# An eight-layer transformer on one core: the prologue reordered, with the first sequence's norms between the weight halves and the null keys loaded first

## The chip, the cores and the metric

One core of a Trainium2 chip runs one program. The metric is device time in microseconds (us), the median of the runs shown. The core has five engines with a queue of instructions each, executed in order: PE (matrix products), ACT (activations, copies), DVE (elementwise work, reductions), POOL (elementwise work), and SP, which here only issues DMA transfers. Engines wait for each other through semaphores: an instruction may wait until a counter has reached a value.

## The reference

The input is 16 sequences of 256 tokens with 128 features. Eight residual sublayers follow each other, each on the layer norm of what stands there. Only the first one is touched by the change:

```python
def _L0_attn_ref(x, gamma, w_q, w_kv, null_kv, q_scale, k_scale, w_out):
    xn = (x - mu) * rsqrt(var + LN_EPS) * gamma            # a second layer norm, inside
    q = (xn @ w_q)   -> 16 heads of 64
    k, v = split(xn @ w_kv) -> 16 heads of 64
    nkv = null_kv.reshape(16, 2, 2, 64)                    # 2 null keys and values a head
    k = concat([null keys, k]);  v = concat([null values, v])
    q = l2norm(q) * q_scale;  k = l2norm(k) * k_scale
    sim = q @ k * 8 + alibi distance, causal mask
    out = softmax(sim) @ v
    return out @ w_out
x = x + _L0_attn_ref(_layernorm(x), ...)
x = x + _L0_ffn_ref(_layernorm(x), ...)                    # and six more sublayers
```

## The kernel before

Stage 0 (class `Wide`, kind 0) is that first sublayer. A planner (`ticks`, line 97) sets the order by hand-written numbers: a tick is a step of the plan, and every engine walks through the same list of pieces. Sequence b starts at tick 16 b with a piece `prep` of several parts; its four units (four heads each) start at ticks 16 b + 8, + 12, + 16, + 20 and have 23 parts (line 142 to 153). A part is a few instructions on one or more engines.

What `prep` does, by part: 0, the statistics of the two 128-token tiles on DVE (`dve_stats`) and, on POOL, their reciprocal roots (`pool_rstd`, L2599 and L2601, a power by -0.5); 2, the first norm `z` on DVE (`dve_z`, L2607) and the statistics of it, 4, the second norm; `zT_at` = 6, PE transposes it (L2586), ACT copies it (L576), DVE makes the low half (L715): matrices are held as a high half `[:, 0]` and a low half `[:, 1]`, and a product is three matrix products of halves (`mm3`, L2578 to L2580). `sn_at` = 8: PE multiplies by the 32 *null-key columns* of `wA` (3072 to 3103), which give each query's product with the null keys before it is normed; ACT copies that (`sn`, L583), and DVE reads it in `dve_null` (L834), eight parts into each unit.

What a unit does: `qk`, PE makes q, then k (6 matrix products each), ACT squares and copies them (L596, L597), DVE sums the squares (L726), POOL takes the root (L912, 2.9 us) and scales (L917); `turn`, PE transposes (L2586), ACT makes the high halves QH and KH (L607), DVE the low ones; then row maxima `mx`, scores `st`, the product with the values `pv`, the output. The scores need two constants from memory, `KB` (the distances) and `on`, which pass through two staging buffers `stg[0]`, `stg[1]` of 256 KB: first three pieces of null values (`nvs`, worked up by DVE in `dve_nvs`, L810 to L817), then four of `KB` and `on` (copied by ACT in `act_kb`, L565). SP issues the load of a piece once the piece two places before it has been read from its buffer (`sp_stage`, L2630).

Ahead of stage 0 stands the prologue, the functions `pre_*`. SP issues all loads into one queue, in the order of `pre_sp`. The first sublayer's weights q, k, v (`a0_w`, six pieces of 512 columns) land in a scratch buffer `FW`; ACT copies the high halves (L2659), DVE (pieces 0, 1, 3, 4) and POOL (2, 5) subtract to get the low ones (`a0_low`, L2666). Then the null-key columns are made: DVE squares the null keys (L2682), PE sums over a head (L2709, bank `nk2`), DVE clips (L2684), POOL takes the power -0.5 (L2734), DVE scales (L2687 to L2696), PE multiplies by the transposed query weights `wqT` (L2714, bank `nq`), DVE writes both halves to `wA` (L2699, L2701).

`FW` lies in the memory in which stage 0's own tiles lie, so every engine but PE waits at the entry of stage 0 for the whole prologue; PE waits for the same before its first product with `wA`:

```python
def weights(self, port, name):            # L2541
    for sem, n in self.loaded[name]:
        port.wait_ge(sem, n)              # a0: all six low halves, and the wO load
    if name == "a0":
        port.wait_ge(*self.ps.read("nq")) # the null-key columns are written
def stage_free(self, port, s):            # L2547
    if s == 0:
        self.weights(port, "a0")
        port.wait_ge(self.masks_in, 2)
```

Of the kernel before, what the change touches and what calls it, by code (L numbers as in the profile page):

```python
# [127 lines left out]
class Wide:  # L128
# [9 lines left out]
    def __init__(self, K, s, kind, loads=(), behind=None):  # L138
        self.K, self.s, self.kind = K, s, kind
        self.causal = kind == 0  # L140
        if kind == 0:
            first, last, unit = 8, 9, 23
# [5 lines left out]
        self.zT_at, self.sn_at = (6, 8) if kind == 0 else (4, 99)  # L148
# [55 lines left out]
        K.end_scratch()  # L204
# [40 lines left out]
    def is_early(self, name, a, k):  # L245

        return self.kind == 2 and name == "prep" and a[0] < 2 and k in (0, 2, 4)
# [64 lines left out]
    def pe_prep(self, pe, b, k):  # L312
# [10 lines left out]
        if k == self.sn_at:  # L323
            ps = K.ps.take(pe, self.G, "sn", s, b)
            pe.wait_ge(*K.ps.read("zT", s, b))
            K.weights(pe, "a0")
            for i in range(2):
# [5 lines left out]
    def pe_unit(self, pe, b, u, k):  # L333
# [186 lines left out]
    def pe_out(self, pe, g, u):  # L520
# [3 lines left out]
        Y = [K.ps.take(pe, self.G, "Y", s, g, par) for par in range(2)]  # L524
        pe.wait_ge(*K.ps.read("pv", s, g))
# [159 lines left out]
    def dve_prep(self, dv, b, k):  # L685
# [4 lines left out]
        if self.kind == 2 and b == 0 and k == 3:  # L690
            dv.wait_ge(*K.ps.filled("bias"))
            e.tensor_copy(self.bias[:, :], K.ps.ap("bias")[:, 0:128]).then_inc(K.ps.out_of("bias"), 1)
        if k == 0:
# [1721 lines left out]
class Core:  # L2415


    def __init__(self, nc, ctx, t, out):
# [54 lines left out]
        self.FW = self.scratch("FW", [128, 10784], F32)  # L2473
        self.end_scratch()
        self.nk = self.FW[:, 9504:10784]
# [27 lines left out]
        self.loaded["a0"] = [(self.a0_lo_v, 4), (self.a0_lo_p, 2), (self.wo_in, 16)]  # L2503
# [21 lines left out]

    def end_scratch(self):
# [14 lines left out]
    def weights(self, port, name):  # L2541
        for sem, n in self.loaded[name]:
            port.wait_ge(sem, n)
        if name == "a0":
            port.wait_ge(*self.ps.read("nq"))

    def stage_free(self, port, s):  # L2547

        if s == 0:
            self.weights(port, "a0")  # L2550
            port.wait_ge(self.masks_in, 2)
        elif s == 6:
# [3 lines left out]
        else:  # L2556
# [80 lines left out]
    def pre_sp(self, sp):  # L2637
        t, FW, nk, e, c_in = self.t, self.FW, self.nk, sp.e, self.c_in
        e.dma_start(self.par[:, :], t["par"]).then_inc(self.par_in, 16)
        e.dma_start(self.ident[:, :], t["ident"]).then_inc(self.ident_in, 16)  # L2640
        e.dma_start(self.XR[:, 0:8, :], t["x"][:, 0:8, :]).then_inc(self.x_in[0], 16)
        for a in range(6):
            e.dma_start(FW[:, 4096 + 512 * a:4608 + 512 * a], t["a0_w"][:, 512 * a:512 * a + 512]).then_inc(
                self.a0_in[a], 16)
        e.dma_start(self.wO[:, :], t["a0_w"][:, 3072:4096]).then_inc(self.wo_in, 16)
        e.dma_start(FW[:, 640:1408], t["mk"]).then_inc(c_in["mkd"], 16)
# [5 lines left out]
        e.dma_start(nk[:, 0:16], t["nk"]).then_inc(c_in["nk"], 16)  # L2652
        e.dma_start(nk[:, 32:160], t["blk"]).then_inc(c_in["blk"], 16)
# [242 lines left out]
```

## Time and profile before

| | us |
|---|---|
| median of the runs shown (3) | 2607.7 |
| lowest and highest of them | 2597.29, 2611.27 |
| profiled execution, its own time | 2604.87 |
| its span, first to last instruction | 2603.1 |
| PE busy (matrix products) | 2382.6 (92%) |
| DVE, POOL, ACT busy | 1684.1, 1575.3, 1477.2 |
| mean granted clock of PE | 0.974 |

The span is the time between the first and the last instruction on the core; 1.77 us of the execution lie outside it. Busy shares are means over eight stages that have different limits. The change lies in the first 40 us, so what it does is read there: which wait ended last before the first products, and from where on PE runs without a gap. Times in the rows are us from the span's start.

### The profile page before, as it was taken

The page shows a single profiled execution, that of the slowest core. Times are in us where ns is not written, and L with a number is a line of the kernel's source. Part 1 is how long each engine was busy: PE and PEld are TensorE (multiplying, and loading weights), DVE is VectorE, ACT ScalarE, POOL GpSimd, SP SyncE. Part 2 cuts the span into 40 slices and gives each one's busy share as a digit, 9 for nine tenths or more (in the row PEclk, how much of TensorE's full clock was granted, in tenths as well). Part 3 has the DMA queues.
Part 4 walks back from the last instruction along what each step waited for, and adds up shares of the span by engine and source line. Part 5 has one row for each costly group of instructions (what it writes and reads, how often), then busy time and mean ns, then how long its engine had stood idle before and what let it go on. Part 6 is the DMA issues. An engine that isn't in the chain of part 4 may idle for free. (4 is left out here: it accounts for less than half of the span.)

```text
span 2603.1 us, 62284 instructions
## 1 busy us (share of the span) xinstructions
PE 2382.6 (92%) x23977; PEld 1851.5 (71%) x23977; DVE 1684.1 (65%) x4424; ACT 1477.2 (57%) x3068; POOL 1575.3 (61%) x2498
## 2 busy tenths in 40 slices
PE   3999999999999879988999999999999958788897
PEld 3888888888887546656777787777778747455555
DVE  4677777777675357774544467777777622577676
ACT  3666666666665457765444466666666523466665
POOL 4678777777785354443433267777777721666664
PEclk9999999999999979999999999999999979899999
DMA  5960000000000010000000000000000045000000
GB/s 201 328 209 2 2 2 2 2 2 2 2 2 2 1 45 2 2 2 12 21 1 1 3 2 6 6 6 4 6 6 5 5 124 184 17 10 8 8 4 33
DMA packets 23111, 83.10 MB, mean 32 GB/s; under 512 B 4097, under 2 KB 11010, under 8 KB 21794
## 3 DMA queue, kind: packets, MB, share of 16 engines
q1 hardware_dynamic: 19666, 71.90, 8.6%
q0 software_dynamic: 3152, 7.21, 0.9%
q8 instruction: 193, 3.16, 0.5%
q14 instruction: 100, 0.82, 0.1%
HBM read 71.89 MB, written 46.79 MB: 46 GB/s over the span
## 5 line engine op out<-in xcount | busy, mean ns | idle before, releaser
L891 POOL TENSOR_TENSOR XR<-XR,T 128x256 f32<-128x256 f32 x512 | 376.5, 735 | 152.9 <-DVE T L770 122.7
L645 ACT ACTIVATE P<-ps 128x384 f32<-128x384 f32 (+1 forms) x512 | 250.6, 541 | 180.0 <-PE ps L2583 178.6
L2583 PE MATMUL ps<-P,V 128*64 128x256 f32 (+3 forms) x4096 | 332.8, 346 | 9.9 <-DVE O L1377 7.9
L1361 DVE TENSOR_REDUCE bm<-ps 128x3 f32<-128x384 f32 x512 | 260.2, 550 | 110.5 <-PE ps L2583 109.5
L2583 PEld LDWEIGHTS ps<-P,V 128*64 128x64 f32 (+1 forms) x4096 | 185.7, 123 | 131.0 <-issue 34.3
L1296 ACT ACTIVATE P<-ps 128x768 f32<-128x768 f32 x256 | 207.7, 811 | 97.6 <-PE ps L2583 96.7
L781 DVE TENSOR_REDUCE sm<-ps 128x2 f32<-128x512 f32 (+1 forms) x256 | 130.8, 553 | 181.0 <-PE ps L2583 180.9
L1461 POOL TENSOR_SCALAR_AFFINE_SELECT P<-P 128x512 f32<-128x512 f32 x256 | 162.6, 635 | 119.2 <-ACT P L1296 116.5
L904 POOL TENSOR_TENSOR PS<-P 128x256 f32<-128x256 f32 x256 | 181.6, 735 | 70.5 <-ACT P L645 70.1
L2583 PE MATMUL ps<-mk,identb 128*128 128x256 bf16 (+1 forms) x1024 | 204.9, 293 | 14.4 <-DVE bm L1361 12.2
L912 POOL TENSOR_TENSOR ss<-ss,nhalf 128x16 f32<-128x16 f32 x64 | 187.7, 2933 | 5.3
L770 DVE TENSOR_TENSOR T<-ps,rs 128x512 f32<-128x512 f32 x256 | 163.9, 682 | 9.7 <-PE ps L2583 8.3
L2578 PE MATMUL ps<-wA,zT 128*128 128x256 f32 (+1 forms) x544 | 168.9, 311 | 1.3 <-issue 1.3
L2583 PE MATMUL ps<-QH,KH 64*128 64x256 f32 (+1 forms) x1024 | 163.1, 314 | 1.0 <-ACT MT L632 0.9
L757 DVE TENSOR_REDUCE nm<-ps 128x2 fp32r<-128x512 f32 x256 | 161.9, 676 | 2.6 <-PE ps L2583 2.6
L653 ACT ACTIVATE OT<-ps 128x512 f32<-128x512 f32 x128 | 76.5, 598 | 153.0 <-PE ps L2583 153.0
L2601 POOL TENSOR_TENSOR stat<-stat,nhalf 128x1 f32<-128x1 f32 x256 | 147.2, 575 | 21.3
L2579 PE MATMUL ps<-wA,zT 128*128 128x256 f32 (+1 forms) x544 | 154.1, 284 | 0.0
L1668 POOL TENSOR_TENSOR hr<-hf,hr 128x512 fp32r<-128x512 f32 x48 | 62.0, 1292 | 150.5 <-DVE hr L1657 138.5
L2580 PE MATMUL ps<-wA,zT 128*128 128x256 f32 (+1 forms) x544 | 153.0, 282 | 0.0
L2583 PE MATMUL ps<-QH,KL 64*128 64x256 f32 (+1 forms) x1024 | 144.9, 279 | 0.0
L2583 PE MATMUL ps<-MT,KB 64*128 64x256 f32 (+1 forms) x1024 | 144.7, 278 | 0.0
(309 smaller groups left out, 7007.3 us busy)
## 6 DMA issues: line engine op xcount, KB each, us to landing
rows_i<-in_zero SPq DMA_DIRECT2D x16, 1208.0 KB, 31.2
rows_o<-in_zero SPq DMA_DIRECT2D x16, 1208.0 KB, 80.6
w<-in_m_w SPq DMA_DIRECT2D x23, 578.0 KB, 4.0
zt<-rows_i SPq DMA_DIRECT2D x23, 128.0 KB, 3.3
rows_o<-yo POOLq DMA_DIRECT2D x23, 128.0 KB, 3.9
stg<-in_t_w SPq DMA_DIRECT2D x11, 256.0 KB, 2.7
XR<-in_x SPq DMA_DIRECT2D x4, 512.0 KB, 8.6
out<-XR SPq DMA_DIRECT2D x8, 256.0 KB, 2.0
```

The source lines that it names most:

```text
L645: e.activation(self.P[at % 6][:, :], K.ps.ap("st", s, g, h)[:, 0:self.w], ACT.Exp, bias=0.0, scale=1.0 if kind == 0 else 0.125).then_inc(K ...
L757: e.tensor_reduce(nm[:, :, 64 * par + n], ps[:, :].rearrange("p (t c) -> p t c", t=2), X, ALU.max, negate=True).then_inc(K.ps.out_of("mx", ...
L770: e.tensor_tensor(self.T[g % 2][:, par], K.ps.ap("Y", s, g, par)[:, :].rearrange("p (a t c) -> p a t c", a=2, t=2), r[:, par].unsqueeze(3) ...
L891: p = po.e.tensor_tensor(x, x, self.T[g % 2][:, par, pr], ALU.add)
L904: po.e.tensor_tensor(self.PS[g % 2][:, h, :], P[:, 0:256], P[:, 256:512], ALU.add).then_inc(self.halved, 1)
L912: d = po.step(e.tensor_tensor(ss[:, 32:48], ss[:, 16:32], K.nhalf[:, 0:16], ALU.pow))
L1296: e.activation(self.P[(2 * g + n) % 6][:, :, 0:384], K.ps.ap("st", s, g, n)[:, :, 0:384], ACT.Exp, bias=0.0, scale=self.scale).then_inc(K. ...
L1361: e.tensor_reduce(bm[:, h, :], K.ps.ap("mx", s, g, h)[:, 0:384].rearrange("p (a c) -> p a c", c=128), X, ALU.max, negate=True).then_inc(K. ...
L1461: e.affine_select(own, own, [[0, 4], [1, 128]], ALU.is_ge, 0.0, base=0, channel_multiplier=-1).then_inc(self.masked, 1)
L2578: self.te.matmul(o, L[0], R[0], start=start, stop=False)
L2579: self.te.matmul(o, L[1], R[0], start=False, stop=False)
L2583: return self.te.matmul(o, l, r, start=start, stop=True, skip_group_check=True)
```

## The change

Loads: the null keys `nk` (8 KB) and the block matrix `blk` (64 KB) are issued ahead of `x`, and `wqT` (512 KB) ahead of the last three quarters of `x`. `FW` is halved and lies beside stage 0's tiles, not under them, so that nobody waits for it to be free. The wait at the entry of stage 0 is gone. Each use now waits for what it needs: q and k for the low halves 0 to 3, v for 4 and 5 as well, the output for `wO`, the null-key product for its columns.

The first sequence's parts 0, 2, 4 are taken out of the plan and written into the prologue, between DVE's low halves 0 to 3; POOL does their roots first, then the null keys' power, then halves 4 and 5. DVE's casts of the identity and the masks and its null-key scaling stand behind `zT` (`mid_dve`, part 7 of the first `prep`), its null-key columns at part 12 (`late_dve`). In every sequence the null-key product `sn` moves from part 8 to part 12. No arithmetic is added or taken away.

```diff
-            first, last, unit = 8, 9, 23
+            first, last, unit = 8, 13, 23
...
-        self.zT_at, self.sn_at = (6, 8) if kind == 0 else (4, 99)
+        self.zT_at, self.sn_at = (6, 12) if kind == 0 else (4, 99)
...
-        K.end_scratch()
+        if kind == 0:
+            K.beside("FW", [128, 5120])
+        else:
+            K.end_scratch()
...
+        if self.kind == 0:
+            return name == "prep" and a[0] == 0 and k in (0, 2, 4)
...
             K.weights(pe, "a0")
+            if b == 0:
+                K.pre_pe_null(pe, self.G)
+                pe.wait_ge(*K.ps.read("nq"))
...
+            if kind == 0:
+                pe.wait_ge(K.a0_lo_p, 2)
...
+        pe.wait_ge(K.wo_in, 16 if self.kind == 0 else 32)
...
+        if self.kind == 0 and b == 0 and k == 7:
+            K.mid_dve(dv)
+        if self.kind == 0 and b == 0 and k == 12:
+            K.late_dve(dv)
...
-        self.FW = self.scratch("FW", [128, 10784], F32)
-        self.end_scratch()
-        self.nk = self.FW[:, 9504:10784]
...
-        self.loaded["a0"] = [(self.a0_lo_v, 4), (self.a0_lo_p, 2), (self.wo_in, 16)]
+        self.loaded["a0"] = [(self.a0_lo_v, 4)]
...
+    def beside(self, name, shape):
+
+        left = self.nc.sbuf_bytes_remaining
+        self.FW = self.scratch(name, shape, F32)
+        self.nk = self.FW[:, 3840:5120]
+        self.end_scratch()
+        self.left = left
...
-        if name == "a0":
-            port.wait_ge(*self.ps.read("nq"))
-        if s == 0:
-            self.weights(port, "a0")
-            port.wait_ge(self.masks_in, 2)
-        elif s == 6:
+        if s == 6:
             self.moe_done(port)
         elif s in (1, 5):
             port.wait_ge(*self.stages[s - 1].done(NSEQ - 1))
-        else:
+        elif s:
...
+        e.dma_start(nk[:, 0:16], t["nk"]).then_inc(c_in["nk"], 16)
+        e.dma_start(nk[:, 32:160], t["blk"]).then_inc(c_in["blk"], 16)
         e.dma_start(self.XR[:, 0:8, :], t["x"][:, 0:8, :]).then_inc(self.x_in[0], 16)
         for a in range(6):
-            e.dma_start(FW[:, 4096 + 512 * a:4608 + 512 * a], t["a0_w"][:, 512 * a:512 * a + 512]).then_inc(
...
-        e.dma_start(FW[:, 640:1408], t["mk"]).then_inc(c_in["mkd"], 16)
+        e.dma_start(FW[:, 3072:3840], t["mk"]).then_inc(c_in["mkd"], 16)
+        e.dma_start(nk[:, 256:1280], t["wqT"]).then_inc(c_in["wqT"], 16)
         for i in range(1, 4):
...
-        e.dma_start(nk[:, 0:16], t["nk"]).then_inc(c_in["nk"], 16)
-        e.dma_start(nk[:, 32:160], t["blk"]).then_inc(c_in["blk"], 16)
-        e.dma_start(nk[:, 256:1280], t["wqT"]).then_inc(c_in["wqT"], 16)
...
+        e, nk, first = dv.e, self.nk, self.stages[0]
+        dv.wait_ge(self.c_in["nk"], 16)
+        e.tensor_tensor(nk[:, 16:32], nk[:, 0:16], nk[:, 0:16], ALU.mult).then_inc(self.nk_sq, 1)
+        first.dve_prep(dv, 0, 0)
+        dv.wait_ge(*self.ps.filled("nk2"))
+        e.tensor_scalar(nk[:, 160:176], self.ps.ap("nk2")[:, 0:16], 1e-24, None, ALU.max, ALU.bypass).then_inc(
+            self.ps.out_of("nk2"), 1)
+        self.a0_low(dv, 0).then_inc(self.a0_lo_v, 1)
+        first.dve_prep(dv, 0, 2)
+        self.a0_low(dv, 1).then_inc(self.a0_lo_v, 1)
+        self.a0_low(dv, 2).then_inc(self.a0_lo_v, 1)
+        first.dve_prep(dv, 0, 4)
+        self.a0_low(dv, 3).then_inc(self.a0_lo_v, 1)
+        dv.wait_ge(self.par_in, 16)
+        e.tensor_scalar(self.qs8[:, :], self.pc("qs"), 8.0, None, ALU.mult, ALU.bypass).then_inc(self.qs8_in, 1)
+
+    def mid_dve(self, dv):
+
         e, FW, nk, c_in = dv.e, self.FW, self.nk, self.c_in
-        for a in range(6):
-            if a % 3 != 2:
-                self.a0_low(dv, a).then_inc(self.a0_lo_v, 1)
...
+        e.tensor_copy(self.mk[:, :, :].rearrange("p a b -> p (a b)"), FW[:, 3072:3840]).then_inc(self.masks_in, 1)
         dv.wait_ge(self.nk_pow, 1)
...
+
+    def late_dve(self, dv):
+
+        e = dv.e
         dv.wait_ge(*self.ps.filled("nq"))
         q = self.ps.ap("nq")[:, 0:32]
         d = dv.step(e.tensor_copy(self.wA[:, 0, 3072:3104], q))
         dv.after(d)
         e.tensor_tensor(self.wA[:, 1, 3072:3104], q, fv(self.wA[:, 0, 3072:3104]), ALU.subtract).then_inc(
             self.ps.out_of("nq"), 1)
+        e.tensor_scalar(self.om_r[:, :], self.pc("mu_r"), -1.0, 1.0, ALU.mult, ALU.add).then_inc(self.om_in, 1)
+        e.tensor_scalar(self.om_k[:, :], self.pc("mu_k"), -1.0, 1.0, ALU.mult, ALU.add).then_inc(self.om_in, 1)
...
-        ps = self.ps.take(pe, (1,), "nq")
+
+    def pre_pe_null(self, pe, ring):
+
+        nk = self.nk
+        ps = self.ps.take(pe, ring, "nq")
         pe.wait_ge(self.nk_unit, 2)
         pe.wait_ge(self.c_in["wqT"], 16)
...
-        for a in (2, 5):
-            self.a0_low(po, a).then_inc(self.a0_lo_p, 1)
+        for i in range(2):
+            self.pool_rstd(po, i)
+        for i in range(2, 4):
+            self.pool_rstd(po, i)
         po.wait_ge(*self.ps.read("nk2"))
         po.e.tensor_tensor(nk[:, 176:192], nk[:, 160:176], self.nhalf[:, 0:16], ALU.pow).then_inc(self.nk_pow, 1)
+        for a in (4, 5):
+            self.a0_low(po, a).then_inc(self.a0_lo_p, 1)
```

On DVE, at the start of the program: the piece before, from the low halves to the first statistics (`wA<-FW,wA` are the low halves, `FW<-` the null keys).

```order
L2666 TENSOR_TENSOR wA<-FW,wA 128x512 [waits a0_hi,a0_in4]
L2674 CAST identb<-ident 128x128 [waits id_in]
L2676 CAST mk<-FW 128x768 [waits mkd_in]
...
L2682 TENSOR_TENSOR FW<-FW 128x16 [waits nk_in]
L2684 TENSOR_SCALAR FW<-ps 128x16 [waits full0]
L2687 TENSOR_TENSOR FW<-FW 128x16 [waits nk_pow]
L2690 TENSOR_SCALAR FW<-FW,par,qs 128x16 [waits qs8_in,own_dve]
L2696 COPY FW<-FW 64x8x2 [waits nk_zero,own_dve]
...
L2699 CAST wA<-ps 128x32 [waits full1]
L2701 TENSOR_TENSOR wA<-ps,wA 128x32 [waits own_dve]
L2592 BN_STATS stat<-XR 128x6 [waits out1,masks_in,wo_in,x_in0,a0_lo_p,a0_lo_v]
```

And now, from the start to the first staged null values:

```order
L2686 TENSOR_TENSOR FW<-FW 128x16 [waits nk_in]
L2607 BN_STATS stat<-XR 128x6 [waits x_in0]
...
L2689 TENSOR_SCALAR FW<-ps 128x16 [waits full0]
L2681 TENSOR_TENSOR wA<-FW,wA 128x512 [waits a0_hi,a0_in0]
L2622 TENSOR_SCALAR z_0<-XR,stat 128x128 [waits rstd,mv] x2
...
L2681 TENSOR_TENSOR wA<-FW,wA 128x512 [waits a0_hi,a0_in1]
L2681 TENSOR_TENSOR wA<-FW,wA 128x512 [waits a0_hi,a0_in2]
L2622 TENSOR_SCALAR z_1<-z_0,stat 128x128 [waits rstd,mv] x2
L2681 TENSOR_TENSOR wA<-FW,wA 128x512 [waits a0_hi,a0_in3]
...
L730 SCALAR_TENSOR_TENSOR zT_0<-ps,par,zT_0 128x256 [waits z_hi0]
L2704 CAST identb<-ident 128x128 [waits id_in]
L2706 CAST mk<-FW 128x768 [waits mkd_in]
```

The first statistics stand second and wait for `x` alone; the low halves stand between the norms, and the rest of the null-key work is behind `zT`.

On PE, before: the null-key product with `wqT` (`ps<-FW 128x4`) stands ahead of the first transposes, and the 32-column product `sn` ahead of q and k.

```order
L2709 MATMUL ps<-FW 128x16 [waits blk_in,nk_sq]
L2714 MATMUL ps<-FW 128x4 [waits wqT_in,nk_unit]
...
L2586 MATMUL ps<-ident,z_1 128x128 [waits zs,id_in,out0]
L2586 MATMUL ps<-ident,z_1 128x128
L2578 MATMUL ps<-wA,zT_0 128x32 [waits a0_lo_p,a0_lo_v,wo_in,out0,out1]
L2579 MATMUL ps<-wA,zT_0 128x32
...
L2578 MATMUL ps<-wA,zT_0 128x256
```

Now the first unit's q and k (128x256) come first, the two null-key products behind them and ahead of the second unit's q and k.

```order
L2736 MATMUL ps<-FW 128x16 [waits blk_in,nk_sq]
L2601 MATMUL ps<-ident,z_1 128x128 [waits zs,id_in,out0]
...
L2593 MATMUL ps<-wA,zT_0 128x256 [waits a0_lo_v,out0]
...
L2745 MATMUL ps<-FW 128x4 [waits wqT_in,nk_unit]
L2745 MATMUL ps<-FW 128x4 x7
L2593 MATMUL ps<-wA,zT_0 128x32 [waits out4]
L2594 MATMUL ps<-wA,zT_0 128x32
...
L2593 MATMUL ps<-wA,zT_0 128x256
```

On SP, the end of the prologue's loads and the first staged piece, before:

```order
L2653 DMA FW<-in_blk 128x128
L2654 DMA FW<-in_wqT 128x1024
L2630 DMA stg<-in_nvs 96x512 [waits out1,wo_in,masks_in,a0_lo_p,a0_lo_v]
L2630 DMA stg<-in_nvs 96x512
L2630 DMA stg<-in_nvs 96x16 [waits nvs_in0]
L2630 DMA stg<-in_kb 128x512 [waits nvs_in0] x2
```

and now:

```order
L2666 DMA XR<-in_x 128x1024 x3
L2667 DMA wN<-in_wn 128x256
L2668 DMA gw<-in_gw 128x8
L2669 DMA cst<-in_cst 8x59
L2645 DMA stg<-in_nvs 96x512 x2
L2645 DMA stg<-in_nvs 96x16 [waits nvs_in0]
L2645 DMA stg<-in_kb 128x512 [waits nvs_in0] x2
```

The first two staged pieces wait for nothing; the third and those of `kb` wait as before.

## Rows read from the trace of the kernel before

**Rows 1.** Stretches of PE (start:end, length, busy us, granted clock, DMA share, GB/s)

```profile
64.00:74.00 10.00, 9.29 (x52) 0.50 1.01 326
...
100.00:790.00 690.00, 687.30 (x7999) 1.00 0.11 36
```

**Rows 2.** Stretches of all engines at the end of the loads (POOL stands last)

```profile
16.00:18.00 2.00, 0.00 (x0) 0.00 (x0) 0.00 (x0) 0.00 (x0) 0.00 (x0) 1.00 0.96 332
```

**Rows 3.** Loads as SP issues them (start, us in issue)

```profile
1.84 0.43 SPq L2641 DMA_DIRECT2D XR<-in_x  x1
...
9.89 0.36 SPq L2652 DMA_DIRECT2D FW<-in_nk  x1
...
10.76 0.43 SPq L2654 DMA_DIRECT2D FW<-in_wqT  x1
27.50 9.62 SPq L2630 DMA_DIRECT2D stg<-in_nvs  x3
```

**Rows 4.** From issue to landing, the tile XR

```profile
DMA to landing us min/median/max: 3.7/8.6/9.7
```

**Rows 5.** From issue to landing, two loads (the last figure)

```profile
FW<-in_wqT SPq DMA_DIRECT2D x1, 512.0 KB, 8.6
...
stg<-in_nvs SPq DMA_DIRECT2D x2, 192.0 KB, 2.6
```

**Rows 6.** Timeline, the chain of the prologue (start, us, engine, line)

```profile
18.24 0.18 DVE L2682 TENSOR_TENSOR FW<-FW 128x16 f32<-128x16 f32 x1 [3.84 <-DMA FW<-in_nk]
...
19.39 2.92 POOL L2734 TENSOR_TENSOR FW<-FW,nhalf 128x16 f32<-128x16 f32 x1 [5.73 <-DVE FW L2684]
...
22.89 0.37 DVE L2696 COPY FW<-FW 64x16 f32<-64x16 f32 x2
...
23.31 3.58 PE L2714 MATMUL ps<-FW 128*128 128x4 f32 x16 [4.21 <-DVE FW L2696]
...
27.64 0.29 DVE L2592 BATCH_NORM_STATS2 stat<-XR 128x6 f32<-128x128 f32 x1 [0.30 <-DVE wA L2701]
...
33.44 0.66 PE L2586 MATMUL ps<-ident,z 128*128 128x128 f32 x2 [6.55 <-DVE z L2607]
...
34.80 0.48 DVE L715 SCALAR_TENSOR_TENSOR zT<-ps,par,zT 128x256 fp32r<-128x256 f32 x1 [1.51 <-ACT zT L576]
```

**Rows 7.** Timeline, weight halves and casts

```profile
8.71 3.28 ACT L2659 ACTIVATE wA<-FW 128x512 fp32r<-128x512 f32 x5 [1.36 <-DMA FW<-in_a_w]
...
9.44 0.69 DVE L2666 TENSOR_TENSOR wA<-FW,wA 128x512 fp32r<-128x512 f32 x1 [1.29 <-ACT wA L2659]
...
12.13 1.53 POOL L2666 TENSOR_TENSOR wA<-FW,wA 128x512 fp32r<-128x512 f32 x1 [0.73 <-ACT wA L2659]
12.47 1.28 DVE L2674 CAST identb<-ident 128x128 bf16<-128x128 f32 x1
13.67 0.55 DVE L2676 CAST mk<-FW 128x768 bf16<-128x768 f32 x1
```

**Rows 8.** Timeline of DVE, from the first null values to the last sum

```profile
35.20 0.41 DVE L810 CAST nvs<-stg 96x512 fp32r<-96x512 f32 x1
...
40.73 0.69 DVE L726 TENSOR_REDUCE ss<-sqr 128x8 f32<-128x512 f32 x1 [0.54 <-ACT raw L597]
```

**Rows 9.** Timeline of ACT, from the last staged constant to KH

```profile
46.88 0.31 ACT L565 ACTIVATE on<-stg 128x128 fp32r<-128x128 f32 x1 [0.85 <-DMA stg<-in_kb]
...
49.57 0.72 ACT L607 ACTIVATE KH<-ps,par 128x512 fp32r<-128x512 f32 x1
```

**Rows 10.** Timeline of PE, the last of the first four q and k

```profile
40.87 0.28 PE L2580 MATMUL ps<-wA,zT 128*128 128x256 f32 x1
```

**Rows 11.** The copy of the null-key product and its reader (ns min/median/max)

```profile
L834 DVE TENSOR_TENSOR sm<-sn,ss x126: 152/159/716, 51.1 to 799.1; 128x8 f32<-128x8 f32 x126
L583 ACT ACTIVATE sn<-ps x16: 223/224/224, 36.9 to 748.6; 128x64 f32<-128x64 f32 x16
```

**Rows 12.** Waits of PE from 110 to 790 us (in all, times, longest)

```profile
PE ps L2586 <- POOL pn L928: 0.5, 1, 0.5
```

More of the change, by code:

```diff
@@ L2640, in pre_sp @@
         e.dma_start(self.ident[:, :], t["ident"]).then_inc(self.ident_in, 16)
+        e.dma_start(nk[:, 0:16], t["nk"]).then_inc(c_in["nk"], 16)
+        e.dma_start(nk[:, 32:160], t["blk"]).then_inc(c_in["blk"], 16)
         e.dma_start(self.XR[:, 0:8, :], t["x"][:, 0:8, :]).then_inc(self.x_in[0], 16)
         for a in range(6):
-            e.dma_start(FW[:, 4096 + 512 * a:4608 + 512 * a], t["a0_w"][:, 512 * a:512 * a + 512]).then_inc(
+            e.dma_start(FW[:, 512 * a:512 * a + 512], t["a0_w"][:, 512 * a:512 * a + 512]).then_inc(
                 self.a0_in[a], 16)
         e.dma_start(self.wO[:, :], t["a0_w"][:, 3072:4096]).then_inc(self.wo_in, 16)
-        e.dma_start(FW[:, 640:1408], t["mk"]).then_inc(c_in["mkd"], 16)
+        e.dma_start(FW[:, 3072:3840], t["mk"]).then_inc(c_in["mkd"], 16)
+        e.dma_start(nk[:, 256:1280], t["wqT"]).then_inc(c_in["wqT"], 16)
         for i in range(1, 4):
@@ L2658, in pre_act @@
             ac.wait_ge(self.a0_in[a], 16)
-            ac.e.activation(self.wA[:, 0, 512 * a:512 * a + 512], self.FW[:, 4096 + 512 * a:4608 + 512 * a],
+            ac.e.activation(self.wA[:, 0, 512 * a:512 * a + 512], self.FW[:, 512 * a:512 * a + 512],
                             ACT.Copy).then_inc(self.a0_hi, 1)
     def a0_low(self, port, a):
-        c, src = slice(512 * a, 512 * a + 512), self.FW[:, 4096 + 512 * a:4608 + 512 * a]
+        c, src = slice(512 * a, 512 * a + 512), self.FW[:, 512 * a:512 * a + 512]
         port.wait_ge(self.a0_in[a], 16)
@@ L2675, in pre_dve @@
         dv.wait_ge(c_in["mkd"], 16)
-        e.tensor_copy(self.mk[:, :, :].rearrange("p a b -> p (a b)"), FW[:, 640:1408]).then_inc(self.masks_in, 1)
-        dv.wait_ge(self.par_in, 16)
-        e.tensor_scalar(self.qs8[:, :], self.pc("qs"), 8.0, None, ALU.mult, ALU.bypass).then_inc(self.qs8_in, 1)
-        e.tensor_scalar(self.om_r[:, :], self.pc("mu_r"), -1.0, 1.0, ALU.mult, ALU.add).then_inc(self.om_in, 1)
-        e.tensor_scalar(self.om_k[:, :], self.pc("mu_k"), -1.0, 1.0, ALU.mult, ALU.add).then_inc(self.om_in, 1)
-        dv.wait_ge(c_in["nk"], 16)
-        e.tensor_tensor(nk[:, 16:32], nk[:, 0:16], nk[:, 0:16], ALU.mult).then_inc(self.nk_sq, 1)
-        dv.wait_ge(*self.ps.filled("nk2"))
-        e.tensor_scalar(nk[:, 160:176], self.ps.ap("nk2")[:, 0:16], 1e-24, None, ALU.max, ALU.bypass).then_inc(
-            self.ps.out_of("nk2"), 1)
+        e.tensor_copy(self.mk[:, :, :].rearrange("p a b -> p (a b)"), FW[:, 3072:3840]).then_inc(self.masks_in, 1)
         dv.wait_ge(self.nk_pow, 1)
```

## Prediction

> **What bounds the kernel now.** I read three views: the stretches of PE, to see where it is full; then the timeline of the first 50 us, to see what it waits for before that; then the loads. From 100 to 790 us PE is busy 687.3 of 690 us at the full clock, and it is busy 9.29 of the 10 us from 64 on [rows 1]. So stage 0 is bound by PE, and what the prologue can give is the start of that full stretch, shifted as a whole: nothing that is saved ahead of it is worth more or less than the shift.
>
> What holds that start is a chain. The null keys are nearly last in the load queue and land at 18.24; the power on POOL ends at 22.31, the product with `wqT` runs from 23.31 to 26.89, the columns are written, and only then, at 27.64, may the first statistics begin, although `x` landed 3.7 us after its issue at 1.84 [rows 3, 4, 6]. From the statistics to the first transposes it is 5.80 us (27.64 to 33.44), and the low half of `zT` ends at 35.28 [rows 6]. DVE then works up the null values from 35.20 [rows 8]. They lie in their buffers since about 30 (issued at 27.50, 2.6 us to landing) [rows 3, 5]. Behind them follow, each waiting for the one before, the loads of `KB`, its copies on ACT, and `on`, which ends at 47.19; the squares of the second unit and QH, KH stand behind `on` in ACT's queue, and KH ends at 50.29, when the first scores can run [rows 9]. From the null values' start to the end of `on` it is 11.99 us, to KH 15.09.
>
> **The change part by part.**
>
> The chain to `zT`. `nk` and `blk` now go ahead of `x`: their two issues take 0.87 us (9.89 to 10.76) [rows 3], so `x` lands at 1.84 + 0.87 + 3.7 = 6.4. The statistics start there instead of at 27.64. Between them and the transposes come three low halves on DVE, 0.69 us each, two of which must also wait for ACT's high halves (the last of these ends at 11.99 now, so about 12.9) [rows 7]. They stand where DVE waits for POOL's roots, so I count one of them, 0.7, on the path: transposes at 6.4 + 5.8 + 0.7 = 12.9, `zT` ready 1.84 later (33.44 to 35.28) at 14.7. That is 20.6 us earlier than now.
>
> The middle piece. Behind `zT` DVE makes the two casts and the null keys' scaling before it may touch the null values. The roots end ahead of the transposes, at about 12.2, the power behind them, 2.92, at 15.1. Casts 0.3 (estimated: the identity has a sixth of the masks' columns) and 0.55, scaling 0.95 (22.31 to 23.26) [rows 6, 7]: DVE is free for the null values at 14.7 + 1.8 = 16.5 (the power is 0.95 before that, so it is not last).
>
> A cast can be held. The identity's cast took 1.28 us while POOL ran a low half from 12.13 to 13.66, and the masks' cast, six times as wide, 0.55 us with POOL idle [rows 7]. POOL now does the power and two low halves (up to 1.53 each) until 15.1 + 3.1 = 18.2, just beside these casts. If the two casts and the last copies each wait for POOL's current instruction, DVE is free at about 18.6. The Trainium skill says it so ("GPSIMD Engine Reference", section 8, Key points): GpSimd shares its SBUF interfaces with VectorE, and they contend where VectorE has two SBUF inputs or a two-port mode. By that rule the piece ends at 18.6, by the bare durations at 16.5; both lie before what comes next, so the rule caps a larger gain and leaves the sum as it is.
>
> The null values. Nothing waits at the stage's entry any more, so SP issues the first two staged pieces right behind the last load, at about 11.2. But they go into the same queue behind all of `x`. Now `wqT`, the last load, lands at 10.76 + 8.6 = 19.36 [rows 3, 5]. The queue is full until then: the DMA engines are busy 0.96 of the time from 16 to 18 us, at 332 GB/s [rows 2]. The order of the loads changes, their bytes do not. To 19.36 I add the first piece, 192 KB at 332 GB/s, 0.59, and the later start of the large loads, 0.87 less 0.22 for the 72 KB that go meanwhile, 0.65: the null values land at 20.6. This is the last of the three that DVE waits for, and so the new start of the chain. Bounds: 19.4 if neither addition counts; 22.6 if a piece issued at 11.6 takes the longest landing of `x`, 9.7 [rows 4], and shares the queue with its neighbour and the delay above (1.3).
>
> From there the old chain runs, shifted: third piece, `KB`, `on` at 20.6 + 11.99 = 32.6. Here one thing is put in: ACT's copy of `sn`, 0.22 us [rows 11], now stands behind `on`. The gain at KH is 35.20 - 20.6 - 0.2 = **14.4 us**, between 12.4 and 15.6 by the bounds.
>
> What is late next, on PE. The product with `wqT`, 3.58 us [rows 6], stands behind the first unit's q and k (from 14.7, some 2.4 us) and ends between 20.7 and 22.2. `sn` behind it waits for DVE's `late_dve`, which stands behind the null values and both sums of squares: 41.42 - 35.20 = 6.22 after their start, plus 0.4 for the columns [rows 8]. Now PE does `sn` and four groups of q and k, 30 products, from 35.28 to 41.15, 5.87 us [rows 6, 10]; `sn` and the second unit's q are 12 of them, 2.4 us. ACT finds that q 9.0 us after the null values' start and looks for it at 12.2: 3.2 us of cover. If that is gone, each us is lost one for one.
>
> Removed at no price: the wait for `wO` and for the low halves 4 and 5 (done by 18.2, wanted by v a dozen parts later). Added: no instruction. `om_r`, `om_k` move to a DVE that waits for `on`.
>
> `sn` in the other 15 sequences. It moves four parts later, and its reader stays. The reader's 126 records, two a unit, lie from 51.1 to 799.1, so a unit lasts 748 / 63 = 11.9 us; today the reader comes two units behind `sn`, then one [rows 11]. No wait of the reader is shown and PE waits once, 0.5 us, for what is made from it [rows 12]. Six products change places on a full PE: 0, within 3 us either way.
>
> **Sum.** The profiled execution took 2604.87 us, 2603.1 of it span. Less 14.4: 2590.5. The median of the runs shown, 2607.7, lies 2.8 above that execution, which would give 2593.3. I take 2592, between the two. The forecast's own range is 2586 to 2598, since three runs of before already spread over 14 us.
>
> **Rivals.**
>
> *A larger gain, 2586.* From 64 to 74 us PE's granted clock is 0.50, 1.2 instead of 2.4 GHz, and it is busy 9.29 us there, after a stretch with gaps [rows 1]. If PE's earlier, closer work leaves the clock up at that place, half of it, 4.6 us, goes too: 2604.87 - 14.4 - 4.6 = 2585.9. Against it: the gaps ahead of 64 us come from POOL's roots, and these move with the chain, so the same gaps return. The null values landing as soon as DVE is free, at 16.5, would give 35.2 - 16.5 - 0.2 = 18.5 and much the same time, 2586.4; the full queue speaks against that.
>
> *A smaller gain, 2595.* The second unit's q comes late: `sn` waits for `late_dve`, or the null values land at 22.6 and the casts are held as well, and 3 us more than the cover are lost. Gain 10, 2594.9. For it: PE, DVE and POOL now pass the null keys to and fro in the middle of the first unit, with 3.2 us of cover only. Against it: the cover stands at either end of the bounds, since both sides move with the null values.
>
> *Slower.* `sn` four parts later stalls every sequence. It decides once the copy of `sn` slips by more than a unit, 11.9 us, past its place; break-even is 14.4 / 15 = 1.0 us a sequence. If PE then waits as long as one root on POOL, 2.92 us [rows 6], behind which the null keys' probabilities would stand, it is 15 x 2.92 = 43.8: 2604.87 - 14.4 + 43.8 = 2634. The reader shows no wait today and half its lead remains, so I hold it unlikely.
>
> **How the numbers follow.** Forecast 0.58, larger 0.14, smaller 0.22, slower 0.06. About 0.5%, 13.0 us, is what a measurement of this kernel can tell from no change. The forecast's 14.4 lies little above it: I give two thirds of it, 0.39, to faster, the rest, 0.19, to no change. Larger is faster but for 0.01; of smaller, 0.03 is faster by luck of the runs. Faster 0.55, same 0.39, slower 0.06. The range that leaves out 2 in 10 reaches 5 us below the larger gain and 9 above the smaller, about as far as the lowest run of before lies from the highest: 2581 to 2604.
>
> **What would show it.** First transposes near 12.9 and `zT` near 14.7; the null values' first cast waiting for its load and starting at 20.6; `on` ending near 32.6; KH near 36; PE full from about 50 instead of 64.7, with a half-clock stretch at its head; units of 11.9 us as now. The forecast is wrong if the null values' cast starts without a wait for its load, if ACT waits for PE between `on` and the second unit's squares, or if the units grow longer.

## The result and the profile after

The changed kernel takes **2589.42 us** (median of 6 runs, 2584.71 to 2596.31), the kernel before 2607.48 (6 runs, 2597.29 to 2611.27): a ratio of **0.9942, 95% interval 0.9924 to 0.9961**, so 15.1 us less (10.2 to 19.8). The two medians by themselves lie 18.1 us apart, which is inside that interval. A second set of runs of the same kernel gave 0.9941 (0.9922 to 0.9961). The forecast was 2592 in 2581 to 2604, from a gain of 14.4.

The profiled execution took 2596.31 us, the longest of its six; its span, 2594.7, is 8.4 us under that of before. That difference is not the gain: in stage 0 the kernel is 16 to 17 us ahead, and this execution loses half of that again in later stages (experiment 1).

PE by stretches in the changed kernel, as [rows 1] (start:end, length, busy us, granted clock, DMA share, GB/s):

```profile
51.50:55.50 4.00, 3.46 (x19) 0.57 1.02 300
55.50:60.00 4.50, 4.50 (x56) 1.00 1.01 337
84.00:774.00 690.00, 687.60 (x8025) 1.00 0.11 37
```

PE is as full as it was, 687.60 of 690 us. Its stretch at half the clock, which took the 10 us from 64 to 74 before, lies within 51.5 to 55.5 here. The chain ahead of it, on DVE, answers to [rows 6 to 8] (start, us, engine, line; in brackets the idle time before and who ended it):

```profile
7.08 0.29 DVE L2607 BATCH_NORM_STATS2 stat<-XR 128x6 f32<-128x128 f32 x1 [3.20 <-DMA XR<-in_x]
...
15.09 0.48 DVE L730 SCALAR_TENSOR_TENSOR zT<-ps,par,zT 128x256 fp32r<-128x256 f32 x1 [0.69 <-ACT zT L587]
15.49 0.22 DVE L2704 CAST identb<-ident 128x128 bf16<-128x128 f32 x1
...
16.26 1.19 DVE L2708 TENSOR_TENSOR FW<-FW 128x16 f32<-128x16 f32 x1
17.48 1.74 DVE L2711 TENSOR_SCALAR FW<-FW,par,qs 128x16 f32<-128x16 f32 x1
19.25 0.37 DVE L2717 COPY FW<-FW 64x16 f32<-64x16 f32 x2
21.38 0.42 DVE L825 CAST nvs<-stg 96x512 fp32r<-96x512 f32 x1 [1.75 <-DMA stg<-in_nvs]
...
26.77 0.18 DVE L2724 CAST wA<-ps 128x32 fp32r<-128x32 f32 x1
```

Statistics start at 7.08 instead of 27.64, and the null values' first cast at 21.38 instead of 35.20. It waits 1.75 us for its load and for nothing else. That load is issued early and lands late, as SP's timeline and the loads' table (last figure: median us from issue to landing) show; against [rows 3, 5], 2.6 us have become 9.7:

```profile
11.62 11.69 SPq L2645 DMA_DIRECT2D stg<-in_nvs  x3
```

```profile
stg<-in_nvs SPq DMA_DIRECT2D x2, 192.0 KB, 9.7
```

POOL's two weight halves (`wA<-FW,wA`) stand at the time of the two long small steps on DVE (16.26 and 17.48); PE's timeline follows, then ACT's, as [rows 9]:

```profile
13.25 2.97 POOL L2767 TENSOR_TENSOR FW<-FW,nhalf 128x16 f32<-128x16 f32 x1
...
16.13 2.52 POOL L2681 TENSOR_TENSOR wA<-FW,wA 128x512 fp32r<-128x512 f32 x2
```

```profile
13.88 0.66 PE L2601 MATMUL ps<-ident,z 128*128 128x128 f32 x2 [8.64 <-DVE z L2622]
...
19.68 3.57 PE L2745 MATMUL ps<-FW 128*128 128x4 f32 x16 [1.13 <-DVE FW L2717]
27.23 0.39 PE L2593 MATMUL ps<-wA,zT 128*128 128x32 f32 x1 [3.98 <-DVE wA L2726]
...
50.87 0.63 PE L2601 MATMUL ps<-ident,raw 128*128 128x128 f32 x4 [2.50 <-POOL raw L932]
```

```profile
32.94 0.31 ACT L576 ACTIVATE on<-stg 128x128 fp32r<-128x128 f32 x1 [0.30 <-DMA stg<-in_kb]
33.16 0.21 ACT L594 ACTIVATE sn<-ps 128x64 f32<-128x64 f32 x1
33.26 0.59 ACT L607 ACTIVATE sqr<-ps 128x512 f32<-128x512 f32 x1
...
35.74 0.73 ACT L618 ACTIVATE KH<-ps,par 128x512 fp32r<-128x512 f32 x1
```

KH ends at 36.47 instead of 50.29, **13.8 us earlier**, and the third unit's transposes, which stand at the head of the half-clock stretch, start 13.8 earlier too: at 50.87 above, and in before at

```profile
64.71 1.09 PE L2586 MATMUL ps<-ident,raw 128*128 128x128 f32 x4 [2.51 <-POOL raw L917]
```

Later the shift (how much earlier an instruction starts than the same one in before) is read at the roots of the squares on POOL, one for each unit. At the ninth (132.25 in before, 115.49 here) it is 16.8, 2.9 more than at those transposes. The shorter half-clock stretch can account for it: 10 us at half the clock before, by the mean clock of 0.57 some 3.5 here, and 6.5 us at half the clock cost at most 3.2 (an estimate from these rows). Another stretch at half the clock, from 38 to 45 here, costs nothing that shows: the shift is 13.8 on either side of it.

### The profile page after: what moved, and what is told of

It reads as the page before. It is cut to its first block and busy times, and to the rows that moved or that the text cites. A ratio compares the mean times of both kernels' runs of the same rounds, so it can differ in the third digit from the quotient of the medians.

```text
span 2594.7 us, 62276 instructions
## 1 busy us (share of the span) xinstructions
PE 2388.0 (92%) x23977; PEld 1854.6 (71%) x23977; DVE 1684.9 (65%) x4424; ACT 1477.3 (57%) x3068; POOL 1575.1 (61%) x2498
```

## The experiments

One table first, from the traces (one profiled execution of each) and the times. "Cast" is the start of the first null-value cast, "head" how much earlier than 50.29 KH ends, "ninth" the shift of the ninth root against 132.25.

| kernel | cast | KH ends | cast to KH | head | ninth | median us | ratio (95%) |
|---|---|---|---|---|---|---|---|
| before | 35.20 | 50.29 | 15.09 | 0 | 0 | 2607.48 | 1 |
| changed | 21.38 | 36.47 | 15.09 | 13.8 | 16.8 | 2589.42 | 0.9942 (0.9924-0.9961) |
| after_again | 21.18 | 36.22 | 15.04 | 14.1 | 16.3 | 2590.24 | 0.9941 (0.9922-0.9961) |
| x_late | 19.18 | 34.26 | 15.08 | 16.0 | 19.4 | 2585.40 | 0.9937 (0.9920-0.9953) |
| halves_late | 20.76 | 35.95 | 15.19 | 14.3 | 16.7 | 2585.09 | 0.9932 (0.9915-0.9949) |
| both | 16.60 | 31.74 | 15.14 | 18.6 | 22.0 | 2580.65 | 0.9915 (0.9898-0.9932) |
| dose | 23.40 | 38.39 | 14.99 | 11.9 | 14.6 | 2588.69 | 0.9949 (0.9933-0.9965) |
| nk_late | 23.30 | 38.49 | 15.19 | 11.8 | 14.7 | 2587.23 | 0.9939 (0.9925-0.9953) |
| before_loads | 31.89 | 46.84 | 14.95 | 3.5 | 4.0 | 2602.51 | 0.9986 (0.9975-0.9997) |
| sn_back | 21.27 | 36.46 | 15.19 | 13.8 | 16.3 | 2592.11 | 0.9955 (0.9941-0.9969) |
| sn_back_2 | 21.23 | 36.41 | 15.18 | 13.9 | 16.4 | 2592.87 | 0.9957 (0.9941-0.9973) |
| kb_first | 18.04 | 30.90 | 12.86 | 19.4 | 22.7 | 2580.83 | 0.9919 (0.9904-0.9934) |
| spin_one | 16.87 | 32.22 | 15.35 | 18.1 | 22.4 | 2581.19 | 0.9907 (0.9888-0.9925) |
| spin_kb | 17.93 | 31.25 | 13.32 | 19.0 | 23.4 | 2579.96 | 0.9902 (0.9883-0.9921) |

Ratios go by the runs of before made beside each (medians 2602.23 to 2607.48); medians of different sets compare to a few us only.

**1. The changed kernel again (after_again)**, no edit.

> The changed kernel once more, unchanged, on the chip of the two runs beside it. Theory (what its first profile lost behind the first stage, 18.8 us ahead of the kernel before at 800 us and 8 at the end, lies in half-clock stretches that fall otherwise in each execution): KH of unit 0 ends at 36 to 36.5 and the shift at 132 us is 16.5 to 17 again; behind 1100 us the shift is another one than in the first profile, 11 to 18; time 2585 to 2592, ratio 0.993 to 0.995. Rival (the loss behind 1100 us is the change's own): the shift falls by 10 us there again and the time is 2594 or more.

The span is 2586.8, 16.3 under before, and behind 1100 us next to nothing is lost: the shift at the last root of squares (800 us in before) is 18.6, at 1100 us 17.6, at the first root of a later stage on POOL (`ds`, 1547 us) 17.2. In the first profile it was 18.8, 17.5 and then 11.5. At the ninth root it is 16.3, a little under the 16.5 that was expected. PE from 1100 to 1560 us in before, the first profile and the second (columns as above):

```profile
1100.00:1560.00 460.00, 427.73 (x3091) 0.99 0.02 6
```

```profile
1100.00:1560.00 460.00, 430.65 (x3035) 0.97 0.02 6
```

```profile
1100.00:1560.00 460.00, 429.49 (x3085) 0.99 0.02 6
```

and two stretches of it in the first profile, then in the second:

```profile
1145.00:1165.00 20.00, 17.38 (x179) 0.77 0.00 1
1195.00:1210.00 15.00, 13.40 (x51) 0.89 0.00 1
```

```profile
1145.00:1165.00 20.00, 16.03 (x200) 1.00 0.00 1
1195.00:1210.00 15.00, 14.82 (x64) 1.00 0.00 1
```

The same code at the same times ran below full clock in one execution and at full clock in the other. On these two stretches the first profile's shift falls from 17.2 to 13.0; its other losses (1.5 near 1450, 3 between 2100 and 2230 us of before) were not taken apart one by one. The rival, a loss of the change's own, falls. The other kernels' profiles agree: from 1100 to 1547 us x_late, halves_late, dose and spin_kb lose at most 0.4 us, while before_loads, which keeps the wait at the entry, loses 3.3.

**2. Which wait sets the start (x_late, halves_late, both, dose).** x_late moves loads on SP, halves_late two operations:

```diff
+            K.late_sp(sp)       # stage 0's SP, behind the last K.sp_stage of kb0
...
+    def late_sp(self, sp):      # takes these loads, and wN, gw, cst, out of pre_sp
+        t, e = self.t, sp.e
         for i in range(1, 4):
             e.dma_start(self.XR[:, 8 * i:8 * i + 8, :], ...)
```

```diff
-        for a in (4, 5):        # pre_pool
-            self.a0_low(po, a).then_inc(self.a0_lo_p, 1)
...
+        for a in (4, 5):        # late_dve, behind om_k
+            self.a0_low(dv, a).then_inc(self.a0_lo_p, 1)
```

> The changed kernel, with the loads of the second to fourth quarter of x (three of 512 KB), of the next stage's weights and of two small tables issued behind the null values' and the key biases' loads instead of ahead of them. Theory (the start of the first sequence hangs on when the null values land, 21.38 us in the profile of the changed kernel): they now land near 16.2, half a us behind wqT (issued 7.68, landing 7.9 later), and the first cast starts when VectorE's middle piece ends, at 19.6; the casts, KB, on and the first keys come 1.7 us earlier (KH ends at 34.7 instead of 36.47) and so does the end. Against the kernel before about -17 us, where the change alone gave about -15. Rival (the squares and their sums, not the null values, set the start): the first cast moves, KH ends at 36.5 as it did, time as the changed kernel's.

> The changed kernel, with the last two low halves of the first weights (two of 128x512) taken from GpSimd at 16.13 and given to VectorE behind the two one-column terms at 27.2, where it has nothing to do until 34.4. Theory: VectorE's two small null-key steps beside those GpSimd halves (1.19 and 1.74 us in the profile of the changed kernel, 0.17 and 0.29 in that of the kernel before) come back to 0.17 and 0.29, the middle piece ends near 17.1 instead of 19.6; but the null values land at 21.38 all the same, so KH ends at 36.5 and the time is the changed kernel's (0, within 1 us). Rival (the middle piece, through nq, is what the start hangs on): KH ends 2.5 us earlier, time -2.5 against the changed kernel.

> The two edits together: x's later quarters loaded behind the null values and key biases, and the two low halves on VectorE at its idle time. Theory: the null values have landed near 16.2 and the middle piece ends near 17.1, so the first cast starts at 17.1 instead of 21.38, KH ends near 32.2 instead of 36.47, and the time is 4.3 us less than the changed kernel's, about -19 to -20 against the kernel before: more than the two edits' separate gains (1.7 and 0) together. Rival (TensorE's head, where its first products and the null keys' product stand in a row, is next within 2 us): KH ends at 34.5 or later, -2 at most.

DVE in x_late (no wait for a load any more), halves_late and both:

```profile
17.01 1.74 DVE L2715 TENSOR_SCALAR FW<-FW,par,qs 128x16 f32<-128x16 f32 x1
...
19.18 0.42 DVE L825 CAST nvs<-stg 96x512 fp32r<-96x512 f32 x1
```

```profile
15.66 0.18 DVE L2708 TENSOR_TENSOR FW<-FW 128x16 f32<-128x16 f32 x1
15.88 0.29 DVE L2711 TENSOR_SCALAR FW<-FW,par,qs 128x16 f32<-128x16 f32 x1
...
20.76 0.42 DVE L825 CAST nvs<-stg 96x512 fp32r<-96x512 f32 x1 [4.18 <-DMA stg<-in_nvs]
```

```profile
15.75 0.29 DVE L2715 TENSOR_SCALAR FW<-FW,par,qs 128x16 f32<-128x16 f32 x1
...
16.60 0.42 DVE L825 CAST nvs<-stg 96x512 fp32r<-96x512 f32 x1
```

Two things hold DVE's first cast: the load, and the middle piece of DVE's work (casts and null-key scaling, between `zT` and the null values). With the load early, the cast goes as soon as the middle piece ends. With POOL's halves away, the two small steps are 0.18 and 0.29 us again (from 1.19 and 1.74), and DVE just waits longer, 4.18, for the load. With both away the cast starts at 16.60. The theory holds in each trace (KH expected at 34.7, 36.5, 32.2; found at 34.26, 35.95, 31.74; the 0.5 of halves_late goes with a load that landed 0.6 earlier). The rivals fall. In time none of the three stands clear of the changed kernel, since the intervals overlap; against before, both gives 0.9915, near 22 us, where 19 to 20 were expected.

The dose moves one zero fill ahead of the null values:

```diff
+            sp.e.dma_start(K.rows_in[0:2416, :].rearrange(...), K.t["zero"]).then_inc(K.blank, 16)
             for n, (a, b) in enumerate(((0, 512), (512, 1024), (1024, 1040))):   # the null values
```

> The changed kernel, with one of the 32 zero fills of 1208 KB, which stand behind all the head's loads, issued ahead of the null values instead. The fills run at 330 GB/s between 60 and 100 us, 3.7 us each. Theory: the null values land 3.7 us later, first cast at 25.0 instead of 21.38, KH ends at 40.1 instead of 36.47, time +3.7 against the changed kernel (about -11 against the kernel before). Rival (the start hangs on something that does not pass through the queue): the first cast moves, KH and the time do not.

DVE in dose:

```profile
23.40 0.42 DVE L825 CAST nvs<-stg 96x512 fp32r<-96x512 f32 x1 [4.21 <-DMA stg<-in_nvs]
```

The cast waits for its load and moved by 2.0 us, not 3.7, and KH by 1.9: the tie holds, the size was wrong. The 192 KB do not wait for the whole 1208 KB ahead of them; how the two share the queue was not pursued. The time, 0.9949, cannot be told from the changed kernel's.

**3. The wait or the loads (nk_late, before_loads).** nk_late is the changed kernel with the three null-key loads last and their steps behind `zT`; POOL's two weight halves stand ahead of the null keys' power there. before_loads is the kernel before with the three loads early:

```diff
-        e.dma_start(nk[:, 0:16], t["nk"]) ...      # nk_late: out here, with blk, and wqT behind mk,
+        e.dma_start(nk[:, 0:16], t["nk"]) ...      # and in behind cst; before_loads: the reverse, in before
```

> The changed kernel, with the null keys, the block matrix and wqT loaded last as in the kernel before, and the null keys' square, sum and clamp moved behind the first sequence's zT on VectorE, TensorE and GpSimd (no wait of all engines at the stage's head). Theory (most of the gain is the removed wait, the early loads give only the last part): the null keys land near 18.2 as in the kernel before; square, sum, clamp, root and the two copies take to 23.3, which holds the null values' casts at 23.3 instead of 21.38; KH ends at 38.4 instead of 36.5, time +1.9 against the changed kernel (about -13 against the kernel before). Rival (the early loads carry the gain): KH ends at 46 or later, time -4 or less against the kernel before.

> The kernel before, with the null keys and the block matrix loaded ahead of x, and wqT ahead of x's later quarters; all waits stay. Theory: VectorE comes to the null keys at 14.4 us, behind its other head work, instead of 18.24, when they landed; everything behind them in the chain to the first statistics is 3.8 us earlier: statistics at 23.8 instead of 27.64, KH of unit 0 ends at 46.5 instead of 50.3, time -3.8 against the kernel before. Rival (the early loads carry the gain): KH ends near 37, time -14. Rival (the loads are nothing by themselves): 0.

DVE in nk_late, then in before_loads:

```profile
18.13 0.18 DVE L2705 TENSOR_TENSOR FW<-FW 128x16 f32<-128x16 f32 x1 [2.21 <-DMA FW<-in_nk]
...
23.30 0.42 DVE L827 CAST nvs<-stg 96x512 fp32r<-96x512 f32 x1
```

```profile
24.32 0.29 DVE L2592 BATCH_NORM_STATS2 stat<-XR 128x6 f32<-128x128 f32 x1 [0.30 <-DVE wA L2701]
```

The null keys landed at 18.13 in nk_late and the cast started at 23.30, KH ended at 38.49: the numbers expected, and 11.8 us of the gain at KH remain without the early loads. Early loads alone give 3.5 us at KH and 0.9986 in time, 3.6 us (0.8 to 6.5). So the early loads give 2 to 3.5 of the 13.8 us, and the rest of the change 10 to 12. That rest is the removed wait together with the first sequence's norms and the null-key product in their new places; how much of it the removed wait gives alone was not tried. The 1.9 us of nk_late don't show in its median.

**4. `sn` four parts later (sn_back, sn_back_2).**

```diff
-                items.append((16 * b, 0, "prep", (b,), last))
+                items.append((16 * b, 0, "prep", (b,), 9 if kind == 0 and b else last))
+        self.sn_of = lambda b: 12 if b == 0 or kind else 8
...
-        if k == self.sn_at:                 # pe_prep and act_prep
+        if k == (self.sn_of(b) if self.kind == 0 else 99):
```

> The changed kernel, with the null-key scores of the 15 later sequences put back from step 12 to step 8 of their preparation (the first sequence keeps step 12). Theory (the gain is made ahead of the first keys, and the later half us of each sequence lies beside other work wherever it stands): KH of unit 0 ends at 36 to 36.5 us as in the changed kernel; the second sequence's six products stand in TensorE's half-clock stretch at 51 to 55 us again, so the first steady point (unit 0's product with V, 62.54) comes up to 0.7 later; the 15 sequences change by 0 (within 0.2 us each); time within 3 us of the changed kernel's, about -14 to -17 against the kernel before. Rival 1 (the move is worth 1 us a sequence or more): 5 us and more slower or faster than the changed kernel. Rival 2 (the move is what shortens the last sequence's idle time on TensorE and the half-clock after it, the 2.2 us that the changed kernel and its four relatives gain between 749 and 800 us of the kernel before): +2 us, and that shift is back.

> The kernel with step 8 for the null-key scores of the 15 later sequences, once more, unchanged. In its first profile the last sequence of stage 0 had a half-clock stretch (granted clock 0.76 from 751.5 to 758.5) as the kernel before has, and the shift of the last root against the ninth was -0.7 us, where the changed kernel's two profiles have +2.0 and +2.4. Theory (that stretch falls as it falls in an execution, since the kernel before with early loads alone has the old step 8 and no such stretch, +2.3): it can be away here, the shift is then +1.5 to +2.5, the time 2587 to 2591. Rival (the old step 8 behind the new head always gives it): the stretch is there again, the shift -1 to 0, the time 2590 to 2593.

The first profile had the half-clock stretch of before at the last sequence, the second, of the same code, had not, nor had before_loads with its old order. PE by stretches in before, sn_back, sn_back_2, before_loads, each at the last sequence:

```profile
768.00:775.00 7.00, 6.15 (x51) 0.76 0.01 2
```

```profile
751.50:758.50 7.00, 5.29 (x35) 0.76 0.01 2
```

```profile
751.50:758.50 7.00, 6.45 (x68) 1.00 0.01 2
```

```profile
763.00:770.00 7.00, 5.84 (x61) 1.00 0.01 2
```

So rival 2 falls, and in stage 0 the move is worth nothing that the second profile shows: the shift at its last root is 18.7, as in the changed kernel's 18.8 and 18.6. But both time sets lie at 0.9955 and 0.9957, some 3 us behind the changed kernel's two, and sn_back_2's median, 2592.87, lies where the rival put it and not the theory; the intervals overlap. Whether the move gives these 3 us, and where, stays open.

**5. What is late next (kb_first, spin_one, spin_kb).** kb_first is both, with the null values loaded to places of their own, 384 KB in one load to tile T and the last 6 KB to `FW`, so that `KB` passes the staging buffers first. The spins put products whose results are overwritten into waits of PE, spin_one into one wait of both, spin_kb into three of kb_first:

```diff
-            n += self.nvs_at                      # kb_first, dve_nvs
-            s = K.stg[n % 2]
-            K.staged(dv, n)
+            s = K.FW[:, 5120:5136] if n == 2 else self.nvs_raw()[:, a:b]
+            dv.wait_ge(self.nvs_ld, 32)
...
+                if (g, n) == (2, 0):              # spin_one, pe_unit, ahead of the wait for unitq
+                    K.spin(pe, ps, 18)            # products of identb and mk, 128x256, into the same bank
```

> The kernel with both edits of the run before it (x's later quarters loaded late, two low halves on VectorE later), and the null values in one load to a place of their own, so that the key biases are the first to go through the two staging buffers, beside the null values and not behind them. Theory (with the null values landed early, the key biases' four loads through two buffers, 22.5 to 28.5 us there, hold ScalarE and with it the second half of the head): the key biases and on are done by 26, ScalarE goes from there to the second unit's squares as its products end, KH of unit 0 ends near 29.3 instead of 31.7, time -2.4 against that kernel, -24 against the kernel before. Rival (VectorE's null-value casts and TensorE's row of products hold KH by themselves): KH ends at 31 or later, time within 1 us of that kernel's.

> The kernel with x's later quarters loaded late and two low halves on VectorE later, with 18 products of 128x256 bf16 of the identity and a mask put in TensorE's wait of 2.5 us (43.6 to 46.15) ahead of the third unit's transposes; their results are overwritten by these transposes. Theory (the half-clock stretch at 46 to 49.3 follows that idle wait): the granted clock stays at full there, some 3.3 us of products take half as long, so everything behind comes 1.5 us earlier, time about -1.5 against that kernel. Rival (the clock falls there whatever TensorE does in the wait): granted clock 0.5 at 46 to 48 as before, time 0 or slightly longer.

> The kernel with the null values in a place of their own, with products like these in three of TensorE's waits of the head: 20 ahead of the null-key scores (20.2 to 23.9), 14 ahead of the first unit's masks and scores, 18 ahead of the third unit's transposes. Theory (each of the three half-clock stretches of that head, 22 to 29, 35 to 39 and 46 to 49, follows such a wait): the clock stays at full through the second unit's products, KH of unit 0 ends at 29.5 instead of 30.9, unit 2's stretch saves 1.5 more, together about -3 against that kernel, near -27 against the kernel before. Rival (the added products delay the true ones as much as the clock gives): KH ends at 30.9 or later, time within 1 us.

In kb_first `on` ends at 25.25 instead of 28.52, but KH only 0.84 earlier. DVE's first cast starts 1.4 us later than in both, since it waits for both loads there and the one of 6 KB came last; and ACT then waits for PE. The rival is nearer. DVE, then ACT there:

```profile
18.04 0.42 DVE L828 CAST nvs<-T 96x512 fp32r<-96x512 f32 x1 [1.19 <-DMA FW<-in_nvs]
```


```profile
24.94 0.31 ACT L576 ACTIVATE on<-stg 128x128 fp32r<-128x128 f32 x1 [1.14 <-DMA stg<-in_kb]
...
26.85 0.60 ACT L607 ACTIVATE sqr<-ps 128x512 f32<-128x512 f32 x1 [1.24 <-PE ps L2598]
...
30.21 0.69 ACT L618 ACTIVATE KH<-ps,par 128x512 fp32r<-128x512 f32 x1 [0.17 <-PE ps L2604]
```

PE in both, then in spin_one, where the wait ahead of the third unit's transposes is filled:

```profile
46.15 1.09 PE L2602 MATMUL ps<-ident,raw 128*128 128x128 f32 x4 [2.51 <-POOL raw L932]
```

```profile
46.00:48.00 2.00, 1.85 (x9) 0.50 0.99 309
48.00:50.00 2.00, 2.00 (x14) 0.71 1.01 309
```

```profile
43.95 2.13 PE L2761 MATMUL ps<-mk,identb 128*128 128x256 bf16 x18
```

```profile
46.00:48.00 2.00, 0.95 (x7) 1.00 1.05 329
48.00:50.00 2.00, 1.99 (x18) 1.00 0.97 309
```

The clock stays at 2.4 GHz with the wait filled. So it does in spin_kb, and in each of the other twelve profiles, where PE waits 2.40 to 2.52 us ahead of these transposes, a stretch at 1.2 GHz sets in during the wait or within 2 us behind it: the fall there does hang on the idle wait. Between KH and the ninth root spin_one gains 4.3 us, both 3.5: 0.9 of the 1.5 expected, since PE now waits for POOL instead (0.45 us ahead of these transposes, 0.60 behind them). In spin_kb the second and third of the waits no longer cost clock, but the fall from 22 on moved behind another wait, of 2.29 us ahead of 28.41 (granted clock 0.50 from 30 to 32), and KH ends 0.35 later. Its 0.9902 is the fastest of all and lies clear of the changed kernel, but not of both.

## Why the prediction was right

*The bound and the chain.* Right: the start of the full stretch moved as a whole, and from the null values' cast to KH it stayed 14.95 to 15.35 us in nine kernels besides before, all that stage the null values ahead of `KB`, with the cast anywhere from 16.6 to 31.9. In kb_first and spin_kb, which don't, it was 12.86 and 13.32: the staging order is part of that length. The forecast took 15.09 and 0.2 for `sn`; the copy stands behind `on` at 33.16 as forecast, and its 0.2 was in the scatter.

*The chain to `zT`.* Transposes at 13.88 (forecast 12.9), low half of `zT` at 15.57 (14.7): `x` landed at 7.1 instead of 6.4. That was not on the path.

*The middle piece.* It ended at 19.62, not at 16.5 or 18.6, so neither price was enough; 0.9 of that is `zT`. The hold by POOL was the right kind of price, put on the wrong steps: the two casts went at 0.22 and 0.55 us, and it was the scaling behind them, two steps of 128x16, that lasted 1.19 and 1.74 us beside POOL's halves, and 0.18 and 0.29 with the halves away. By the Trainium skill ("GPSIMD Engine Reference", section 8, Key points) GpSimd and VectorE contend for SBUF interfaces where VectorE has two SBUF inputs or a two-port mode; the trace agrees for the first of the two steps, which has two SBUF inputs. The hold cost nothing here, because the load came later still; with the load early (x_late) it cost 2.6 us.

*The null values.* Forecast 20.6, bounds 19.4 to 22.6; found 21.38, and 20.76 to 21.27 in four more runs that load the same way. This is the term that made the gain at KH 13.8 instead of 14.4; x_late, which moves the loads alone, shows that it set the start.

*What is late next.* `sn` on PE started at 27.23, ACT went from `on` through `sn` to the squares without a wait for PE: the cover held, the smaller gain did not come.

*`sn` in the others.* 0 within 3 us: as forecast, with 3 us open. The slower rival fell.

*The larger gain* came in part. The half-clock stretch did return, as the forecast argued, but it was shorter than before's 10 us: some 3.5 us in the first profile, nearly 7 in the second, where PE shows

```profile
49.50:51.50 2.00, 0.86 (x4) 0.58 0.91 290
51.50:57.00 5.50, 5.50 (x28) 0.53 1.00 318
```

From KH to the ninth root it gave 2.9 and 2.2 us. The forecast had this at 4.6 or nothing. Why it is shorter was not settled: a wait of 2.5 us for POOL stands ahead of it in both kernels.

*The sum.* 14.4 forecast; 13.8 at KH, 16.3 to 16.8 at the ninth root, 15.1 (10.2 to 19.8) in time. The mechanism and its size at KH were right; that the time came within 1 us of the sum is partly luck, since 0.6 us less at KH, some 2 to 3 more from the half clock and losses behind stage 0 that differ from execution to execution happen to cancel.

## What to carry to other kernels

When a wait of all engines goes, look at what the freed queue delivers, and when: the new start was set by the landing of a small load behind large ones that nobody needed yet, and moving those, with POOL's two contending steps, gave a third more at the marker (18.6 against 13.8 us). Follow one marker event (here KH) through all variants; it told 0.5 us apart where the time of the whole kernel could not tell 3. And read a profile's later losses against a second execution before explaining them.

## What was not expected of the hardware

- A 192 KB load took 9.7 us from issue to landing behind the head's other loads, 2.6 alone; with 1208 KB more ahead of it, it came only 2.0 us later (dose).
- Two DVE steps on 128x16 values took 1.19 and 1.74 us beside POOL's 128x512 subtractions, six to seven times their 0.18 and 0.29.
- After a wait of 2.51 us for POOL (both) PE's clock was at half for some 3 us; 18 small products in the wait kept it at full (spin_one). The same code lost clock at 1145 us in one execution and not in the other, worth several us of 2590.
